# The last stage's buffers in a place of their own, and one gate of all engines taken out

## The edit

The buffers of stage E (`row_in`, `xn_in`, `w_of`, `xT_d`, `silu_d`, `hid_d`) shared their addresses with buffers of the stages before; now each has its own, next to the other buffers that last through the kernel. An unused buffer goes. The gate between stages C and E goes, on all four engines. ScalarE and VectorE wait instead for the tables (`table_step` at `T_ALL`); GpSimd and TensorE go straight on, into waits that stage E already had.

```diff
@@ -205,6 +205,12 @@
         pad_rows = sb("pad_rows", [P, RW])
+        row_in = sb("row_in", [P, ROW_BUFFERS, GROUP, RW])
+        xn_in = sb("xn_in", [P, 2, GROUP, P])
+        w_of = sb("w_of", [P, WEIGHT_BUFFERS, GROUP, WIDE_W])
+        xT_d = sb("xT_d", [P, 2, GROUP * P])
+        silu_d = sb("silu_d", [P, 2, GROUP * P])
+        hid_d = sb("hid_d", [P, 2, GROUP * P])
...
@@ -216,10 +222,6 @@
-        (row_in, xn_in, w_of, xT_d, silu_d, hid_d) = region(
-            row_in=[P, ROW_BUFFERS, GROUP, RW], xn_in=[P, 2, GROUP, P], w_of=[P, WEIGHT_BUFFERS, GROUP, WIDE_W], xT_d=[P, 2, GROUP * P],
-            silu_d=[P, 2, GROUP * P], hid_d=[P, 2, GROUP * P])
-        index_d = sb("index_d", [P, ROW_BUFFERS, GROUP], I32)
...
@@ -228,7 +230,7 @@
-        phase_end = [sem(f"phase_end{k}") for k in range(3)]
+        phase_end = [sem(f"phase_end{k}") for k in range(2)]
...
@@ -1655,7 +1657,6 @@
             c_gpsimd(pool)
-            phase_gate(pool, 2)
             e_gpsimd(pool)
...
@@ -1688,7 +1689,7 @@
             nc.scalar.preload_act_table_set("silu_and_others")
-            phase_gate(act, 2)
+            act.wait_ge(table_step, T_ALL)
             e_scalar(act)
...
@@ -1698,7 +1699,7 @@
             c_vector(dve)
-            phase_gate(dve, 2)
+            dve.wait_ge(table_step, T_ALL)
             e_vector(dve)
...
@@ -1716,7 +1717,6 @@
             c_tensor(pe)
-            phase_gate(pe, 2)
             e_tensor(pe)
```

## The program it belongs to

```python
def _L1_ffn_ref(x, gate_w, gate_b, w1, w2, w3):
    logits = jnp.einsum('bsd,de->bse', x, gate_w) + gate_b
    probs = jax.nn.softmax(logits, axis=-1)
    top_probs, top_idx = jax.lax.top_k(probs, 2)
    top_probs = top_probs / jnp.sum(top_probs, axis=-1, keepdims=True)
    dispatch = jnp.sum(jax.nn.one_hot(top_idx, n_experts, dtype=x.dtype) * top_probs[..., None], axis=-2)
    h1 = jnp.einsum('bsd,edh->bseh', x, w1)
    h2 = jnp.einsum('bsd,edh->bseh', x, w2)
    hidden = jax.nn.silu(h1) * h2
    expert_out = jnp.einsum('bseh,eho->bseo', hidden, w3)
    return jnp.einsum('bseo,bse->bso', expert_out, dispatch)
...
x = x + _L1_conv_ref(_ln_c(x), ...)
t = _to_tokens(x)
t = t + _L1_ffn_ref(_ln_t(t), ...)
```

## The kernel as it stood

| | before |
|---|---|
| time, median of 3 runs | 833.54 us (828.49 to 849.18) |
| the profiled execution: its own time | 830.68 us |
| its span | 828.9 us |
| mean granted TensorE clock in it | 0.799 of full speed |
| TensorE busy | 649.3 us (78% of the span) |
| VectorE busy | 389.4 us (47%) |
| ScalarE busy | 373.8 us (45%) |
| GpSimd busy | 356.6 us (43%) |
| scatters of half one of stage E (L1479) | 79, 989 ns each |
| scatters of half two of stage E (L1482) | 79, 994 ns each |

### One profiled run, no edit

The page is one execution under the profiler, slowest core; times in us unless marked ns, Lnnn a source line. Parts: engine busy times, 40 slices in busy tenths (PEclk is TensorE's granted clock), DMA queues, the critical chain, the costliest instruction groups (busy, mean ns, idle before and its releaser), DMA issues.

```text
span 828.9 us, 13051 instructions
## 1 busy us (share of the span) xinstructions
PE 649.3 (78%) x3255; PEld 388.1 (47%) x3255; DVE 389.4 (47%) x1402; ACT 373.8 (45%) x778; POOL 356.6 (43%) x361
## 2 busy tenths in 40 slices
PE   4788997999999999999979697651578881676970
PEld 3565665334343343434324354540467770465860
DVE  4575434543433424343536656753355552355540
ACT  2776444655656556665658766520122220222220
POOL 4333222223314243141420026776067777177775
PEclk9997557899999999999999888555585565678565
DMA  3730000413304033140400001113334421323210
GB/s 87 136 73 0 1 0 2 105 33 73 93 14 104 17 88 68 36 104 4 102 0 1 0 14 46 53 53 102 80 102 114 112 81 35 80 76 76 76 50 9
DMA packets 68519, 47.64 MB, mean 57 GB/s; under 512 B 27543, under 2 KB 57197, under 8 KB 68464
## 3 DMA queue, kind: packets, MB, share of 16 engines
q1 hardware_dynamic: 55824, 33.85, 18.3%
q0 software_dynamic: 7104, 10.78, 4.0%
q10 hardware_dynamic: 5536, 2.40, 1.1%
HBM read 33.41 MB, written 15.08 MB: 58 GB/s over the span
## 4 chain that ended last, share of the span: by engine, by line
PE 48%; issue 12%; POOL 12%; DVE 7%; DMA 7%; ACT 6%; SPq 3%; POOLq 3%; DVEq 2%; ACTq 1%
PE ps L727 13%; PE ps L738 12%; POOL by_expert L1240 6%; POOL out L1482 3%; PE ps L1047 3%; PE ps L480 3%; PE ps L502 2%; POOLq L236 2%; DMA row_in<-by_expert 2%; DMA by_expert<-row_in 2%; SPq L1347 2%; POOL by_expert L1479 2%; DVEq L1352 2%; PE ps L699 2%; DVE row_in L1402 2%
## 5 line engine op out<-in xcount | busy, mean ns | idle before, releaser
L793 ACT ACTIVATE hid<-ps,b_b 128x512 f32<-128x512 f32 x256 | 155.2, 688 | 82.6 <-PE ps L727 82.6
L962 POOL TENSOR_TENSOR acc<-acc,yw 128x512 f32<-128x512 f32 x48 | 61.2, 1274 | 179.8 <-DVE yw L916 179.8
L727 PE MATMUL ps<-xT,up_w 64*128 64x512 f32 x512 | 130.8, 625 | 0.4 <-ACTq L236 0.4
L738 PE MATMUL ps<-hid,down_w 128*64 128x512 f32 x512 | 123.8, 605 | 0.0
L1479 POOL DMA_INDIRECT by_expert<-row_in x79 | 78.1, 989 | 49.3 <-DVE row_in L1402 29.5
L1240 POOL DMA_INDIRECT by_expert<-packed,slot x64 | 62.2, 972 | 85.7 <-DVE slot L1196 68.0
L1482 POOL DMA_INDIRECT out<-row_in x79 | 78.5, 994 | 41.0 <-issue 20.8
L1462 ACT ACTIVATE xT_d<-ps 128x512 f32<-128x512 f32 (+2 forms) x42 | 23.9, 572 | 140.6 <-PE ps L1428 134.4
L916 DVE SCALAR_TENSOR_TENSOR yw<-ps,b_b,wbs 128x512 f32<-128x512 f32 x48 | 36.0, 751 | 101.2 <-PE ps L738 100.1
L1428 PE MATMUL ps<-ident,xn_in 128*128 128x128 f32 x158 | 36.4, 372 | 57.7 <-DVE xn_in L1384 57.5
L1446 PE MATMUL ps<-w_of,hid_d 128*128 128x64 f32 x316 | 61.8, 356 | 22.0 <-DVE hid_d L1393 22.0
(11 more groups left out here) (196 smaller groups left out, 1017.6 us busy)
## 6 DMA issues: line engine op xcount, KB each, us to landing
wbs<-routed SPq DMA_DIRECT2D x32, 512.0 KB, 7.2
row_in<-by_expert SPq DMA_DIRECT2D x148, 66.0 KB
x_sb<-in_x SPq DMA_DIRECT2D x32, 64.0 KB, 2.0
by_expert<-pad_rows ACTq DMA_DIRECT2D x24, 66.0 KB
d_all<-in_L_ffn_w SPq DMA_DIRECT2D x3, 512.0 KB
by_expert<-row_in POOLq DMA_INDIRECT x79, 2.4
out<-row_in POOLq DMA_INDIRECT x79, 2.2
up_w<-in_L_ffn_W SPq DMA_DIRECT2D x2, 512.0 KB, 5.5
```

Source lines behind the costliest of these rows:

```text
L727: nc.tensor.matmul(ps[:, UP + u, :], up_w[part_of, blk, :], xT[part_of, b, c * CHUNK:(c + 1) * CHUNK], start=True, stop=True).then_inc(sel ...
L738: last = nc.tensor.matmul(ps[e * CH:(e + 1) * CH, DOWN + s % 2, :], down_w[:, blk, :], hid[:, s % 2, u, :], start=(half == 0), stop=(half ...
L793: nc.scalar.activation(hid[:, s % 2, u, :], ps[:, UP + u, :], ACT.Gelu, bias=b_b1[:, blk:blk + 1]).then_inc(self.act_done, 1)
L962: nc.gpsimd.tensor_tensor(acc[:, c, :], acc[:, c, :], yw[:, s % 2, :], ALU.add).then_inc(self.acc_done, 1)
```

## On the chip

Change in run time: -3.3%.

The kernel after the change took 803.43 us in the median (801.61 to 804.29, 4 executions), the kernel before 841.36 us in the median (828.49 to 863.44, 4 executions, three of which are those of the table before). The ratio is 0.9665, with a 95% interval of 0.9606 to 0.9724: 3.3% faster. The prediction was 825 us, with 816 as the low end of its range.

What follows compares the result with a forecast made beforehand. The gate, not an engine, was taken as the bound where the change acts; 7.6 us off half one took the profiled 830.7 to 823, said as 825 since the median lay a little higher, range 816 to 833.

Steps and rivals of the forecast that it cites:

- within 2%: Whole kernel: the measured time would stay within 2% of the kernel before, given a chance of 91%.
- The step that failed: Stages A to C keep their code, half two moves earlier unchanged, so 7.6 us off the profiled 830.7 give 823.
- The clock: Stages B and E: a lower TensorE clock there was named as a risk that makes the kernel 838 us.
- The gate as what bounds the handover: Stage C to E: no engine is the bound; the waits stay on GpSimd's gate until 581.68 us, tables ready at 570.67.
- The first row: Start of half one in stage E: VectorE takes the first row at about 580 us, 10 us earlier.
- The time from the load to the first row: Start of half one: rows land 2.1 us after the issue of their load, as in half two.
- The gain of 7.6 us: Half one of stage E comes down from 125.8 us to about half two's 118.2, so 7.6 us go.
- The rival: Half one, paced by GpSimd's scatters: early start only moves idle time; lower clock in B or E makes 838; slower by over 2%: 3%.

## Review

### Why the prediction missed

**The main cause of the measured 3.3%** is not what the change does where it acts. It is the granted TensorE clock in stage A, the attention at the start of the kernel, of which the change touches no line. All four executions of the kernel before in that measurement took 828.5 us or more, and in the traced one, a further execution of 830.68 us, the clock stood at 0.50 for over 50 us of stage A. The four of the kernel after took 801.6 to 804.3 us, and the traced one kept the clock at 1.00 past the stage's last activation to `h` (104.8 us). In the two traces stage B starts at 148.8 and 124.7 us, 24.1 of the 29.1 us between the spans.

Run again, the unchanged kernel before showed the other kind too: with the clock kept in stage A its stage B began at 129.6 us and its span was 811.6, against 828.9. So 19.2 of the 24.1 us lie between two executions of one program. The other 4.9 come from the start of stage A: the matmul on `h` ran at full speed (1.07 us instead of 1.97) from its second turn in the kernel after, at 20.2 us, and only from its third in the kernel before run again, at 30.4. Whether the change has a part in that isn't shown, but it is of little weight in the times: with the gate out and stages A to C at their old addresses stage B began at 129.2 us, and that execution took 802.93 us all the same.

The kernel after had long executions too, 3 in 10 when it was run again (830.7 to 855.4 us) beside 7 at 801.7 to 809.6. That every long execution lost its clock in stage A is seen in the three that were traced (spans 825.4, 828.1 and 828.9, all of kernels with the gate), and inferred for the others from their length and from their mean clock, mostly 0.78 to 0.81 where the short ones have 0.81 to 0.84. One of 835.4 us has a mean clock of 0.823, and none of those at 850 to 864 us was traced; what makes these so long stays open.

**Luck or rate.** With 19 of 44 executions of the kernel before long, four long ones in a row have a chance of between 3 and 4%, if they are independent of one another. The kernel after had 3 long ones in 14. It may be that the gate's code makes long executions more frequent (28 in 60 with it, 4 in 18 without); the counts are too small to say. What is shown is that both kinds occur with and without the gate.

**What the change is worth** in the short executions: 5.9 us, 809.19 to 803.25, medians on one chip; their ratio is 0.9934 (0.9888 to 0.998). So there the change stays within 2%, as was forecast. With the gate put back and only the buffers in their own place the ratio to the kernel before is 0.9994 (0.9956 to 1.0031): the new place alone gave nothing, and it is needed only to let the gate go.

**The step that failed** is "stages A to C keep their code. So 7.6 us off the profiled 830.7". Same code was taken for same time. The base was an execution with a loss that isn't in every one: the short executions of the kernel before lie near 809 us, and 809 less the gain is what the kernel after took. Three executions with a spread from 828.5 to 849.2 could have warned of it. The clock was named as a risk, but for stages B and E, and only as one that could make the kernel slower.

**The gate as what bounds the handover** from stage C to stage E was right. The first row was forecast about 10 us earlier, and measured from SyncE's first load it came 9.3 us earlier (2.75 us behind it against 12.0). The time from the load to the first row, forecast as 2.1 us, measured 2.75.

**The gain of 7.6 us** was the other term that missed. It was read as half one of stage E coming down from 125.8 us, first load to end of last scatter, to about 118.2. The end was right: the four traces without the gate (the one with the added matmuls in stage A among them) have 118.1, 118.1, 119.1 and 119.1 us. The start was one trace, and two more with the whole gate have 123.0; why the first took 2.8 us longer isn't shown. The means differ by 5.3 us, close to the 5.9 of the times. So the first row gains 9.3 us, the first scatter 6.2 (11.8 us behind the first load instead of 18.0), and the end of half one 5.3. Rows of later groups are then waited for, ScalarE's first block comes behind its own loads, and most scatters (75 of 78 steps in the kernel after) follow one another at GpSimd's pace of 1.29 us.

**The rival** said that an early start would only move idle time, and that a lower clock in stage B or E would make it 838 us. Some 4 of the 9.3 us went that way, not all, and stage B was as long in both traces (274.9 and 274.4 us).

### What to carry to other kernels

Before a small change is judged, look whether stages that it doesn't touch have kept their length: compare the first start of a line in each stage in both traces. Here that comparison gave 24 of 29 us to a stage with no changed line. Then run both kernels again, often enough to see whether their executions fall into groups: with four executions each the ratio was 0.9665, with 7 short ones of the kernel after against 13 of the kernel before it was 0.9934.

A gate of all engines costs more than its own wait when work that needs only part of what it waits for stands behind it: here table look-ups, weight copies and row loads. Waiting for the tables instead took 5 to 6 us off. With the gate kept and only the first weights copied ahead of it, the first scatter came 15.4 us behind the first load, against 18.0 with the whole gate and 11.8 without: less than half of that gain.

### What was not expected of the hardware

TensorE's clock can fall to half while the engine is mostly busy. In the 10 us ahead of the loss in the kernel before (63 to 73 us) it was busy 7.34 us at a clock of 1.00, and its longest wait from 40 us on was 0.95 us; then the clock stood at 0.50, at 9.05 busy us in 10, while each half image of stage A took 9.9 us instead of 6.1 to 6.3. The same program kept its clock in another execution.

The Trainium skill (TensorE: Matmul & The Clock Gate, Part 1: The HAM clock gate) says that the engine is throttled by default and activity releases it, and that the activity is watched on a clock of its own that doesn't start with the kernel. The traces agree as far as they go: in stage A the matmul on `h` took 1.97 us at its first turn, at 14 us, and 1.07 us later on, and in two executions of the kernel before this began at different turns, with the second in one (22.18 us) and the third in the other (30.42 us). No run here shows the watching itself. The profile's clock row reads 1.00 from 0 to 20 us in all these traces, also where that matmul took 1.97 us, so it can't be trusted for the start.

With three small matmuls in a wait of about 0.9 us in each half image, TensorE's busy time from 20 to 110 us rose from 7.94 to 9.19 of 10 us in the mean, and no execution of 12 was long, where 3 of 14 of the same kernel without them had been. Work without a use, put where the engine waited anyway, cost 1.3 us ahead of stage B (124.7 to 126.0 us). That it prevents the loss is not shown by so few executions.
